# A relative-attention block: the relative-key table turned on TensorE, biases loaded as rows, first transfers in another order

### What does this kernel compute?

```python
xn = layernorm(x)
idx = clip(j - i, -64, 64) + 64            # 129 relative distances
q, k, v = (xn @ W.T + b, as 16 heads of 8, for W, b in (Wq,bq), (Wk,bk), (Wv,bv))
logits = q . k  +  q . embK[idx]            # embK, embV: 129 x 8
w = softmax(logits)
out = w @ v + sum_k w[q,k] * embV[idx[q,k]]
s = out @ Wo.T + bo
g = silu(ffn(xn))                           # fp4 blocks of 16
return x + s * g
```

### What was edited?

The relative-key table is loaded as rows (129 x 8) instead of columns. Its three parts are formed with 128 distances on the partitions, doubled, turned by one transpose on TensorE into the shared bank, and copied by ScalarE into `rel_k`; `d_table` and `d_ends` in memory are gone. The query and key biases and the two end rows come as four rows (`vec_rows`) and are turned into columns by a second transpose in the same job. The end rows of embV are loaded once per partition and spread over the heads by a broadcast operand. SyncE issues the table and the biases ahead of the attention weights, then the zero background, the rest of x, and the feed-forward weights; all of these are ahead of the query parts. The output bias moves behind the first windows, VectorE forms the table before it normalises, and two GpSimd memsets wait for the normalisation.

```diff
-    jobs = [("wqk", -1), ("xn", 0), ("q", 0), ("k", 0), ("v", 0)]
+    jobs = [("wqk", -1), ("tab", 0), ("xn", 0), ("q", 0), ("k", 0), ("v", 0)]
 ...
 @block.sync
             sp.dma_start(xs[:, 0:QT, :], xs_rows[:, 0:QT, :]).then_inc(s_x[0], 16)
+            sp.dma_start(et[:, :], embK[0:P, :]).then_inc(s_et, 16)
+            sp.dma_start(et_last[:, :], bass.AP(embK.tensor, embK.offset + (VOCAB - 1) * DK,
+                                                [[0, P], [1, DK]])).then_inc(s_et, 16)
+            for i, row in enumerate((bq, bk)):
+                sp.dma_start(vec_rows[i:i + 1, :], row.rearrange("(a p) -> a p", a=1)).then_inc(s_bias, 16)
+            sp.dma_start(vec_rows[2:4, :].rearrange("e (h d) -> e h d", d=DK),
+                         bass.AP(embK.tensor, embK.offset, [[(VOCAB - 1) * DK, 2], [0, NH], [1, DK]])).then_inc(s_bias, 16)
             for i, w in enumerate((Wq, Wk, Wv, Wo)):
                 sp.dma_start(w_att[:, i, :], w).then_inc(s_w, 16)
-            sp.dma_start(d_ends[:, :, :], bass.AP(embK.tensor, embK.offset,
-                                                  [[(VOCAB - 1) * DK, 2], [0, NH], [1, DK]])).then_inc(s_endw, 16)
-            sp.dma_start(bias_col[:, 0:1], bq.rearrange("(p a) -> p a", a=1)).then_inc(s_bias, 16)
-            sp.dma_start(bias_col[:, 1:2], bk.rearrange("(p a) -> p a", a=1)).then_inc(s_bias, 16)
-            sp.dma_start(et[:, :], embK.rearrange("r d -> d r"), allow_slow_non_contiguous=True).then_inc(s_et, 16)
-            sp.wait_ge(s_endw, 16)
-            sp.dma_start(ends_col[:, :], d_ends.rearrange("e h d -> (h d) e"),
-                         allow_slow_non_contiguous=True).then_inc(s_end, 16)
-            sp.dma_start(xs[:, QT:UNITS, :], xs_rows[:, QT:UNITS, :]).then_inc(s_x[1], 16)
-
-            sp.wait_ge(g_pad, 1)
-            (seven loads of w_gate, w_up, w_down; bo_row; v_bias)
-            for e in range(2):
-                sp.dma_start(ends_v[:, e, :].rearrange("p (h d) -> p h d", d=DK),
-                             bass.AP(embV.tensor, embV.offset + e * (VOCAB - 1) * DK,
-                                     [[0, P], [0, NH], [1, DK]])).then_inc(s_vb, 16)
             sp.wait_ge(g_zeros, 1)
-            sp.wait_ge(v_et, 9)
-            sp.dma_start(d_table.rearrange("a d r -> d a r"), et_parts[:, :, :]).then_inc(s_etw, 16)
+            for i in range(SRING):
+                zero_background(i)
+            sp.dma_start(xs[:, QT:UNITS, :], xs_rows[:, QT:UNITS, :]).then_inc(s_x[1], 16)
 ...
+            sp.wait_ge(g_pad, 1)
+            (the same seven loads; v_bias)
+            sp.dma_start(ends_v[:, :, :], bass.AP(embV.tensor, embV.offset,
+                                                  [[0, P], [(VOCAB - 1) * DK, 2], [1, DK]])).then_inc(s_vb, 16)
             write_q_parts(0)
-            for i in range(SRING):
-                zero_background(i)
-            sp.wait_ge(s_etw, 16)
-            for e in range(2):
-                sp.dma_start(rel_k[e * ROWS:(e + 1) * ROWS, :], d_table.rearrange("a d r -> (a d) r")).then_inc(s_etr, 16)
             for i in range(6):
                 load_q(0, i)
 ...
+            sp.dma_start(bo_row[:, :], bass.AP(bo.tensor, bo.offset, [[0, P], [1, P]])).then_inc(s_bo, 16)
 @block.gpsimd
-            pool.memset(q_st[:, 0, :, :], 0.0).then_inc(g_qz, 1)
 ...
+            pool.wait_ge(v_ln, 3 + QT)
+            pool.memset(q_st[:, 0, :, :], 0.0).then_inc(g_qz, 1)
             pool.memset(vv[:, :, :, :, :], 1.0).then_inc(g_ones, 1)
             pool.memset(q_st[:, 1, :, :], 0.0).then_inc(g_qz, 1)
 @block.scalar
+            job_full(act, "tab", 0)
+            act.activation(rel_k[:, :], p_m[0:2 * ROWS, 0:P // 2].bitcast(BF16), ACT.Copy).then_inc(a_rk, 1)
+            act.activation(bias_col[:, :], p_m[:, P:P + 4], ACT.Copy).then_inc(m_free, 1)
 @block.vector
             ln_statistics(0, QT, 0)
-            ln_normalise(0, QT, 1, 2)
-            (bias_col from ends_col; the table's parts in 8 partitions x 128)
+            (ident16 from ident; the table's parts in 128 partitions x 8, copied a second time)
+            ln_normalise(0, QT, 1, 2)
+            dve.wait_ge(m_free, JOB[("tab", 0)] + 1)
+            dve.tensor_scalar(bias_col[:, 2:4], bias_col[:, 2:4], bias_col[:, 1:2], None, ALU.add).then_inc(v_kb, 1)
 @block.tensor
+            job_free(pe, "tab", 0)
+            pe.wait_ge(v_i16, 1)
+            pe.wait_ge(v_et, 10)
+            pe.transpose(p_m[0:2 * ROWS, 0:P // 2].bitcast(BF16), et_parts[:, :, :, :].rearrange("r e a d -> r (e a d)"),
+                         ident16[:, :])
+            pe.wait_ge(s_bias, 16 * 3)
+            turn(p_m[:, P:P + 4], vec_rows[:, :]).then_inc(m_full, 1)
 ...
-            pe.wait_ge(s_etr, 16 * 2)
+            pe.wait_ge(a_rk, 1)
             for g in range(AHEAD):
                 rel_scores(g, 0)
```

More of the change, by code:

```diff
@@ L129, in build @@
         d_embv = nc.dram_tensor("d_embv", (XT, DK), F32).ap()
-        d_ends = nc.dram_tensor("d_ends", (2, NH, DK), F32).ap()
-        d_table = nc.dram_tensor("d_table", (len(PAIRS), DK, P), BF16).ap()
         ident = sb("ident", [P, P])
@@ L143, in build @@
         rel_vr = sb("rel_vr", [P, P * DK])
-        ends_col = sb("ends_col", [P, 2])
+        vec_rows = sb("vec_rows", [4, P])
         bias_col = sb("bias_col", [P, 4])
@@ L200, in build @@
         at = 4 * WC + UNITS * P + 6 * UNITS
-        ends_v = spare[:, at:at + 2 * P].rearrange("p (e c) -> p e c", e=2)
+        ends_v = spare[:, at:at + 2 * DK].rearrange("p (e c) -> p e c", e=2)
         own_src = spare[:, at + 2 * P:at + 3 * P].rearrange("p (a b) -> p a b", b=32)
[L203 to L206, removed]
         at = at + 3 * P
+        et = spare[:, at:at + DK]
+        et_last = spare[:, at + DK:at + 2 * DK]
+        et_d = spare[:, at + 2 * DK:at + 3 * DK]
+        at = at + 4 * DK
+        et_parts = spare[:, at:at + ROWS].bitcast(BF16).rearrange("r (e a d) -> r e a d", e=2, a=len(PAIRS))
+        ident16 = spare[:, at + ROWS:at + ROWS + P // 2].bitcast(BF16)
+        at = at + ROWS + P // 2
         mv = spare[:, at:at + 2 * UNITS].rearrange("p (u s) -> p u s", s=2)
@@ L227, in build @@
         s_et = sem("embK_loaded")
-        s_endw = sem("embK_ends_written")
-        s_end = sem("embK_ends_loaded")
         s_vtw = sem("embV_table_written")
         s_vt = sem("embV_table_loaded")
-        s_etw = sem("rel_k_parts_written")
-        s_etr = sem("rel_k_loaded")
+        v_i16 = sem("identity_cast")
+        a_rk = sem("rel_k_copied")
+        a_vec = sem("bias_columns_copied")
         s_z = sem("skew_background_zeroed")
@@ L343, in _ @@
-            sp.dma_start(et[:, :], embK.rearrange("r d -> d r"), allow_slow_non_contiguous=True).then_inc(s_et, 16)
-            sp.wait_ge(s_endw, 16)
-            sp.dma_start(ends_col[:, :], d_ends.rearrange("e h d -> (h d) e"),
-                         allow_slow_non_contiguous=True).then_inc(s_end, 16)
-            sp.dma_start(xs[:, QT:UNITS, :], xs_rows[:, QT:UNITS, :]).then_inc(s_x[1], 16)
-            sp.wait_ge(g_pad, 1)
-            for k, w in enumerate((w_gate, w_up)):
-                for c, (r0, rn) in enumerate(FCH):
-                    sp.dma_start(w_in[0:rn, (3 * k + c) * P:(3 * k + c + 1) * P], w[r0:r0 + rn, :]).then_inc(s_wf, 16)
@@ L353, in _ @@
-            sp.dma_start(w_in[:, 6 * P:WC], w_down).then_inc(s_wf, 16)
-            sp.dma_start(bo_row[:, :], bass.AP(bo.tensor, bo.offset, [[0, P], [1, P]])).then_inc(s_bo, 16)
-            sp.dma_start(v_bias[:, :, :], bass.AP(bv.tensor, bv.offset, [[0, P], [0, 3], [1, P]])).then_inc(s_vb, 16)
-            for e in range(2):
-                sp.dma_start(ends_v[:, e, :].rearrange("p (h d) -> p h d", d=DK),
-                             bass.AP(embV.tensor, embV.offset + e * (VOCAB - 1) * DK,
-                                     [[0, P], [0, NH], [1, DK]])).then_inc(s_vb, 16)
@@ L431, in load_window @@
                   .then_inc(s_br[g % BRING], 16)
-            write_q_parts(0)
-            for i in range(SRING):
-                zero_background(i)
-            sp.wait_ge(s_etw, 16)
-            for e in range(2):
-                sp.dma_start(rel_k[e * ROWS:(e + 1) * ROWS, :], d_table.rearrange("a d r -> (a d) r")).then_inc(s_etr, 16)
+            sp.wait_ge(g_pad, 1)
+            for k, w in enumerate((w_gate, w_up)):
+                for c, (r0, rn) in enumerate(FCH):
+                    sp.dma_start(w_in[0:rn, (3 * k + c) * P:(3 * k + c + 1) * P], w[r0:r0 + rn, :]).then_inc(s_wf, 16)
+            sp.dma_start(w_in[:, 6 * P:WC], w_down).then_inc(s_wf, 16)
+            sp.dma_start(v_bias[:, :, :], bass.AP(bv.tensor, bv.offset, [[0, P], [0, 3], [1, P]])).then_inc(s_vb, 16)
+            sp.dma_start(ends_v[:, :, :], bass.AP(embV.tensor, embV.offset,
+                                                  [[0, P], [(VOCAB - 1) * DK, 2], [1, DK]])).then_inc(s_vb, 16)
+            write_q_parts(0)
             for i in range(6):
@@ L673, in copy_q @@
                 else:
```

(35 more changed lines are left out.)

### What did one profiled run look like?

The page is one execution under the profiler, slowest core; times in us unless marked ns, Lnnn a source line. Parts: engine busy times, 40 slices in busy tenths (PEclk is TensorE's granted clock), DMA queues, the critical chain, the costliest instruction groups (busy, mean ns, idle before and its releaser), DMA issues.

```text
span 529.9 us, 17408 instructions
## 1 busy us (share of the span) xinstructions
PE 428.9 (81%) x6237; PEld 304.5 (57%) x6237; DVE 423.5 (80%) x2020; ACT 381.3 (72%) x761; POOL 327.3 (62%) x398
## 2 busy tenths in 40 slices
PE   1400158779989989899979899899989999999994
PEld 0200035557666756677757657576757676767672
DVE  7602966888978988989869878899879999899962
ACT  2200148778888989688969888889778989898870
POOL 8000743475766676786748585878576768585654
PEclk9999999899998999999989999999999999999998
DMA  5104865534575455427574445356754643534300
GB/s 147 16 5 133 177 168 142 180 121 140 163 179 158 127 155 156 127 88 219 151 172 131 141 135 157 100 153 184 179 140 130 181 145 114 150 111 141 107 14 17
DMA packets 98552, 70.93 MB, mean 134 GB/s; under 512 B 10338, under 2 KB 98210, under 8 KB 98466
## 3 DMA queue, kind: packets, MB, share of 16 engines
q1 hardware_dynamic: 98466, 69.82, 47.6%
HBM read 46.59 MB, written 23.23 MB: 132 GB/s over the span
## 4 chain that ended last, share of the span: by engine, by line
PE 45%; DMA 16%; POOL 12%; DVE 9%; issue 6%; ACT 6%; SPq 4%; POOLq 0%; ACTq 0%; DVEq 0%
PE p_t L1100 13%; PE p_pv L1192 7%; PE p_rv L1218 6%; DMA d_table<-pT 5%; DVE lrow L916 4%; DMA d_skew<-d_rows 4%; DMA win<-d_skew 4%; PE p_s L1166 4%; PE p_m L1100 3%; PE p_m L1256 3%; POOL d_rows L574 3%; PE p_s L1165 3%; ACT lrow L703 2%; POOL steps L571 2%; PE p_r L1153 2%
## 5 line engine op out<-in xcount | busy, mean ns | idle before, releaser
L703 ACT ACTIVATE lrow<-lrow,mins 128x512 f32<-128x512 f32 x256 | 186.8, 730 | 11.3 <-DVE mins L921 10.7
L1100 PE MATMUL p_t<-ident,lrow 128*128 128x128 f32 x1024 | 159.2, 278 | 13.4 <-ACT pT L711 11.1
L711 ACT ACTIVATE pT<-p_t 128x512 f32<-128x512 f32 x256 | 153.5, 600 | 2.3 <-PE p_t L1100 2.1
L1100 PEld LDWEIGHTS p_t<-ident,lrow 128*128 128x128 f32 x1024 | 118.6, 143 | 41.5 <-issue 19.2
L916 DVE CUSTOM_DVE_ANT_0 lrow<-p_s,zeros 128x256 f32<-128x256 f32 (+2 forms) x256 | 93.7, 384 | 49.4 <-PE p_s L1166 30.6
L916 DVE CUSTOM_DVE_ANT_0 lrow<-p_s,win 128x128 f32<-128x128 f32 (+2 forms) x320 | 103.4, 338 | 0.0
L571 POOL TENSOR_TENSOR steps<-band,d_rows 128x512 f32<-128x512 f32 x64 | 67.6, 1056 | 46.0 <-ACT d_rows L719 45.9
L574 POOL TENSOR_TENSOR d_rows<-d_rows,steps 128x512 f32<-128x512 f32 x64 | 82.4, 1288 | 5.0
L1166 PE MATMUL p_s<-k_st,q_st 96*128 96x512 bf16 (+3 forms) x256 | 78.6, 307 | 6.3 <-DMA k_st<-d_parts 4.8
L1192 PE MATMUL p_pv<-pT,vv 128*9 128x128 f32 x2048 | 81.5, 278 | 0.0
L1153 PE MATMUL p_r<-rel_k,q_st 96*128 96x128 bf16 x256 | 36.6, 228 | 42.5 <-DMA q_st<-d_parts 32.8
(11 more groups left out here) (139 smaller groups left out, 691.8 us busy)
## 6 DMA issues: line engine op xcount, KB each, us to landing
win<-d_skew SPq DMA_DIRECT2D x64, 512.0 KB, 4.2
d_skew<-d_rows SPq DMA_DIRECT2D x64, 256.0 KB, 3.8
d_parts<-qk_parts SPq DMA_DIRECT2D x12, 224.0 KB, 3.0
k_st<-d_parts SPq DMA_DIRECT2D x8, 336.0 KB
k_st<-d_parts SPq DMA_DIRECT2D x8, 224.0 KB
d_parts<-qk_parts SPq DMA_DIRECT2D x12, 128.0 KB, 3.9
q_st<-d_parts SPq DMA_DIRECT2D x16, 96.0 KB
d_skew<-zeros SPq DMA_DIRECT2D x2, 512.0 KB, 9.1
```

What stands on the lines that cost most here:

```text
L703: act.activation(lrow[:, n % LRING, :], lrow[:, n % LRING, :], ACT.Exp, bias=mins[:, n % 8, 3:4], scale=-1.0).then_inc(a_p, 1)
L711: act.activation(pT[:, n % PRING, :, :].rearrange("p a b -> p (a b)"), p_t[n % 2][:, :], ACT.Copy)\
L1100: return pe.transpose(dst, src, ident[0:rows, 0:rows])
```

### How long did it take before?

| | before |
|---|---|
| median time of three runs | 527.72 us |
| span of the profiled execution | 529.9 us |
| PE busy | 428.9 us (81%) |
| DVE busy | 423.5 us (80%) |
| ACT busy | 381.3 us (72%) |
| POOL busy | 327.3 us (62%) |
| mean granted clock of TensorE | 0.986 |
| PE busy in the first seven fortieths of the span, in tenths | 1 4 0 0 1 5 8 |

### What was predicted before the run?

The prediction took the kernel's start as the bound: query parts at about 18 us plus 8 to 9 put the first product at 26.5 instead of 54.56; with less contention, 527.7 - 28.7 gives 499 us, between 494 and 506.

### Faster or slower?

Faster: a run takes 4.2% less time than it did.

The changed kernel takes 505.63 us (median of four runs, 503.66 to 508.31) against 527.09 us, a ratio of 0.9575 (95% interval 0.953 to 0.962). The profiled execution's own time is 508.31 us beside a span of 506.6 us. In a second measurement, beside 527.57 us before, it took 509.42 us, a ratio of 0.9651 (0.9606 to 0.9696). So the gain is about 18 to 21 us by the two pairs of medians; the two profiled spans, each of a single execution, are 23.3 us apart.

A forecast was written before the change was run, and what follows sets the result against it.

The forecast's parts named there:

- The cause: SyncE's queue at the start: two copies of value end rows in very small pieces, 30.5 us to land, hold up the table's store.
- two removals: At the start: the key table never leaves the chip, and end rows go once per partition, a sixteenth of the pieces.
- The head start: TensorE's first relative product comes at about 26.5 us instead of 54.56, 28 us less.
- The writes, their wait and the loads: From the query parts' first write to the first relative product: 8 to 9 us instead of 14.25.
- The strongest way to the other side: Zero fill blocks SyncE's queue, 19.23 us of stall returns, other steps cost 10: about 530 us; slower by over 1%: 0.01.
- the added steps on the shared bank: In the slower case, these and the later query memset, before the query parts, cost the other 10 us.
- the earlier start as an equal gain at the end: Engines are full from the first product to the end, so the end moves by as much: 28.7 us.
- less contention with the key stacks: Second transfer of x, zero fill and weights compete less with the key stacks' load: perhaps another microsecond.

### Why was the prediction right, and where its size was off?

**The cause: right, and now shown.** The prediction held that the 12 KB store of the key table was not the reason for its own wait of 26.95 us, but two copies of value end rows just ahead of it in SyncE's queue, in very small pieces (4096 of 32 bytes) that took 30.5 us to land. The runs show it from three sides. With these copies alone made thin (256 pieces) and the table still going through memory, the store's issue fell from 19.23 to 0.30 us and the kernel took 507.0 us against 527.57, a ratio of 0.9605. With the copies in 4096 pieces alone put back into the changed kernel, it took 531.33 us, and the stall stood at the next issue, the writes of the query parts (17.39 us). With the same 128 KB in 2048 pieces of 64 bytes, the landing fell to 12.5 us and the time of the kernel before to 510.49. The main cause of the outcome is thus one edit, the end rows sent once per partition; the table's turn on TensorE and the new order, which the change is named after, add nothing that these runs can tell from zero (0.9651 with interval 0.9606 to 0.9696 with them, 0.9605 with 0.9559 to 0.965 without). The prediction counted two removals as one, the table's way through memory and the small pieces, and didn't split them.

**The head start: right.** The first relative product was forecast at about 26.5 us and came at 25.84. The query parts were expected at about 18 us; they were ready at 17.05, and SyncE wrote them at 17.08. The writes, their wait and the loads took 8.76 us from there, where 8 to 9 were estimated.

**The strongest way to the other side: didn't happen.** It was that the zero fill, now ahead of the query parts, would block the queue as the small copies had. Its issue took 1.33 us, in pieces of 512 bytes and with nothing slow ahead of it. Nor did the added steps on the shared bank delay the query parts, which came 1.9 us earlier than before.

**The term that was mis-sized: the earlier start as an equal gain at the end.** The sum took 28 us at the first product, added somewhat under one for less contention with the key stacks (28.7 together), and carried all of it to the end: "an earlier start should move the end by as much". In the two traces the gain is 28.72 us at the first product, 26.38 at the first scores, 24.89 at the first unit's copy and 23.3 in the span. The forecast of 499 us was 6.6 below the measured 505.63, which lies just inside 494 to 506; the second measurement, 509.42, lies outside, so that the range held was partly luck. Three places of the loss:

- 2.3 us between the first relative product and the first scores. The last key stack landed 10.92 us after its issue instead of 8.43, so the gain expected from less contention had the wrong sign. In the chains of waits of the kernel before and of the changed one:

```profile
62.72 8.43 DMA k_st<-d_parts
```
```profile
33.85 10.92 DMA k_st<-d_parts
```

  The queue is busy throughout: before, the 16 engines are 92% busy from 62.72 us to the landing and move 170 GB/s, after the change they are 89% busy from 33.85 us and move 152. VectorE's work on the weights isn't the cause: with VectorE idle through the load the scores still started at 44.42 us instead of 44.81. What makes the transfers slower stays open.
- 1.5 us in the first unit, on TensorE's clock. In the chain before:

```profile
81.38 0.86 PE p_m L1130 x2
...
86.50 0.63 PE p_t L1100 x4
87.13 0.61 PE p_m L1256 x2
```

  and in the chain after:

```profile
55.01 1.68 PE p_m L1136 x2
...
60.96 1.09 PE p_t L1098 x4
62.05 1.19 PE p_m L1262 x2
```

  These are the same instructions. The projection (55.01) ran at half its pace, as did the transposes and scores ahead of 56.5 us: four transposes took 1.06 us at 53.95 and 0.60 at 56.74. The other two fell into a stretch at half the clock:

```profile
59.94:63.35 3.41, 3.24 (x14) 1.99 (x12) 1.01 (x7) 2.23 (x6) 2.18 (x2) 0.50 1.03 225
```

  The granted clock is 0.50 there, 1.2 GHz; TensorE had come to the full pace at 56.5 us and was busy for 1.63 of the 3.44 us since. The three lines are 1.86 us longer than before, which covers the loss. The kernel before has such a stretch too, at 98.30, where VectorE leads its chain. Not all of this belongs to the change. With only the end rows made thin the projection took 1.72 us in the chain of one trace and 0.91 in the other; in the second trace of the changed kernel it took 1.72 us, the third line kept its 0.61, and a later projection fell into such a stretch (1.99 us instead of 1.14).
- 1.6 us between the second and the third unit's copies, which are 27.69 us apart before and 29.30 after. In that stretch SyncE waits 16.9 us, instead of 15.0, for relative products written askew to land before it reads them back; why they land later stays open.

The rest of the change shows the same thing from another side. In one trace of each on the same chip, the changed kernel has its first product 3.2 us earlier than the kernel with only the end rows made thin, and the spans are equal (507.8 us). The head start is spent again where the next transfers and the clock set the pace.

### What carries over to other kernels?

When a small store or load shows a long wait, look at what was issued ahead of it on the same queue, and count pieces before bytes: here 128 KB in 4096 pieces held up everything behind them for some 20 us, and a broadcast that VectorE can do in an operand should not be done piece by piece by a transfer. Then undo each part of a change alone; this one's gain belongs to the end rows, which its title doesn't name. And credit a head start at the first consumer with less than its size at the end, unless the next transfers are shown to start earlier and land as fast.

### What did the runs show of the hardware?

- SyncE hands over a first 2048 pieces as fast as 256, and then stands. The chain of the kernel before has the issues of the two copies, 2048 pieces each:

```profile
11.83 0.49 SPq L358
12.36 8.50 SPq L358
```

  The thin issue of 256 pieces took 0.49 us too. In the run with two issues of 1024 pieces of 64 bytes both together took 1.11 us, and the stall came at the store behind them (6.78 us). The Trainium skill, in "DMA: Bandwidth & Descriptors", section "Anatomy of one DMA — SWDGE (gpsimd) path", says that many descriptors can be emitted before their cost shows; that section is about transfers issued by GpSimd, and on SyncE's queue the trace agrees for the first 2048, by the 0.49 us, and shows the cost at the next 2048.
- Half as many pieces of twice the size landed in 12.5 us instead of 30.5, better than in proportion. Pieces of 32 bytes went by at one in 9.4 ns with the 16 engines 4.6% busy.
- The column of the granted clock can show 1.00 while TensorE runs at the lower level: from 55.0 to 56.5 us after the change it shows 1.00, and the projection there took 1.68 us instead of 0.86. Four transposes of one form took 1.06 us at 53.95, where the column shows 1.00, 0.60 at 56.74 and 1.09 at 60.96, where it shows 0.50. So at the start of this trace the pace of the instructions tells more than the column.
